# A graph network kernel: far rows padded with zeros, gathers of layer 0 at nine points, a smaller DMA scratch

## What was changed

Three things change. A far row takes 256 values of a partition instead of 192; the last 64 are set to zero once, and the low part is multiplied together with them as a stationary of 128 columns over the whole accumulator, instead of 64 columns on one half. In layer 0 gathers are issued at nine points of each batch instead of ten, two at each (three in the first and in the last of these rounds), so that GpSimd is always nine gathers ahead; before, it gained one gather per batch, from none to 24. The scratch for the descriptors of the software DMA is 8192 bytes; before, it was the default.

```diff
-    RELEASES = UNITS
+    RELEASES = UNITS - 1
+    LEAD = FJ // 2
+    assert FJ % RELEASES == 0 and (FJ + LEAD) % RELEASES == 0
...
-        far_rows = sb("far_rows", [P, 2, FJ, PARTS * D], bf16)
+        far_rows = sb("far_rows", [P, 2, FJ, (PARTS + 1) * D], bf16)
...
-                    far_rows[:, g % 2, j, :], None, parts_d[layer],
+                    far_rows[:, g % 2, j, 0:PARTS * D], None, parts_d[layer],
...
             for g in range(BATCHES - 1):
+                rows = FJ if 0 < g < BATCHES - 2 else FJ + LEAD
                 for point in range(RELEASES):
                     wait_release(g, point)
-                    for n in range(gathered, min(gathered + (2 if point < RELEASES - 1 else 1), BATCHES * FJ)):
+                    for n in range(gathered, gathered + rows // RELEASES):
                         gather_rows(*divmod(n, FJ))
-                        gathered = n + 1
+                    gathered += rows // RELEASES
...
+            nc.vector.memset(far_rows[:, :, :, PARTS * D:(PARTS + 1) * D], 0.0).then_inc(zeros_ready, 1)
...
+                if g == 0:
+                    pe.wait_ge(zeros_ready, 1)
                 for j in range(FJ):
                     nc.tensor.matmul(acc_ps(g, at), far_rows[:, g % 2, j, 0:2 * D], far_masks[:, g % 2, j, :],
                                      start=(j == 0), stop=False)
                 for j in range(FJ):
-                    side = j % 2 * D
-                    last = nc.tensor.matmul(acc_ps(g, at)[side:side + D, :], far_rows[:, g % 2, j, 2 * D:3 * D],
-                                            far_masks[:, g % 2, j, :], start=False, stop=(j >= FJ - 2))
+                    last = nc.tensor.matmul(acc_ps(g, at), far_rows[:, g % 2, j, 2 * D:4 * D],
+                                            far_masks[:, g % 2, j, :], start=False, stop=(j == FJ - 1))
                 last.then_inc(far_summed, 1)
...
-    nc = _bacc.Bacc("TRN2", target_bir_lowering=False, num_devices=1)
+    nc = _bacc.Bacc("TRN2", target_bir_lowering=False, num_devices=1, dynamic_dma_scratch_size=8192)
```

More of the change, by code:

```diff
@@ L351, in gnn_kernel @@
         narrowed = sem("narrowed")
+        zeros_ready = sem("zeros_ready")
         attr_kept = sem("attr_kept")
```

## The computation

```python
def conv(h, W, b):
    m = jnp.concatenate([h[dst], h[src], edge_attr], axis=1) @ W + b
    return jax.ops.segment_sum(m, dst, num_segments=n_nodes)
h = jax.nn.relu(conv(x, W1, b1))        # x: (12500, 64), edge_attr: (212500, 16)
h = jax.nn.relu(conv(h, W2, b2))
return conv(h, W3, b3)                  # then x = _layernorm(x + this)
```

## The kernel as it stood

| | before |
|---|---|
| median of 3 runs | 2756.51 us (2753.72 to 2757.9) |
| profiled execution, its time | 2753.63 us |
| profiled execution, its span | 2751.7 us |
| TensorE busy | 2529.1 us (92%) |
| VectorE busy | 1914.3 us (70%) |
| ScalarE busy | 2010.0 us (73%) |
| GpSimd busy | 1668.9 us (61%), of which the gathers 1617.1 us |
| mean granted TensorE clock | 0.982 |
| chain that ended last | PE 68%, POOL 21%, issue 6%, DVE 3% |

### One profiled run, no edit

How to read it: one execution, slowest core, us unless ns; L and a number is a source line. 1 busy time by engine, 2 the same in 40 slices (tenths; PEclk the granted TensorE clock), 3 DMA queues, 4 the chain that set the end, 5 groups by cost and what they waited for, 6 DMA issues and landing times.

```text
span 2751.7 us, 53486 instructions
## 1 busy us (share of the span) xinstructions
PE 2529.1 (92%) x19203; PEld 1736.4 (63%) x19203; DVE 1914.3 (70%) x4349; ACT 2010.0 (73%) x2852; POOL 1668.9 (61%) x1391
## 2 busy tenths in 40 slices
PE   1599999999999999999999999999997888888887
PEld 0155555555555555555566777777766777777776
DVE  6999999999999999999853333333333555555554
ACT  5698899899899899898614555555556777777776
POOL 5245455454445345345347777777757777777776
PEclk9699999999999999999999999999998999999999
DMA  4443443443533533533557777777775777777774
GB/s 97 117 156 114 166 144 115 175 136 113 184 125 118 188 116 119 189 114 125 199 186 267 253 262 249 261 255 253 259 248 193 242 244 231 244 243 243 240 243 120
DMA packets 257349, 519.43 MB, mean 189 GB/s; under 512 B 153953, under 2 KB 189783, under 8 KB 253888
## 3 DMA queue, kind: packets, MB, share of 16 engines
q1 hardware_dynamic: 152596, 299.50, 33.0%
q10 hardware_dynamic: 57404, 146.14, 14.1%
q0 software_dynamic: 47088, 70.34, 9.5%
HBM read 361.98 MB, written 153.81 MB: 187 GB/s over the span
## 4 chain that ended last, share of the span: by engine, by line
PE 68%; POOL 21%; issue 6%; DVE 3%; ACT 1%; DMA 1%; POOLq 0%; SPq 0%; ACTq 0%; DVEq 0%
POOL far_rows L872 21%; PE ps L1600 21%; PE ps L1571 14%; PE ps L1629 12%; PE ps L1615 9%; PE ps L1648 3%; PE ps L1700 2%; PE ps L1661 2%; PE ps L1701 2%; PE ps L1665 1%; PE ps L1686 1%; PE ps L1675 1%; ACT blocks L955 1%; DVE is_key L1243 0%; DMA far_rows<-in_dst 0%
## 5 line engine op out<-in xcount | busy, mean ns | idle before, releaser
L872 POOL DMA_INDIRECT far_rows<-parts,far_src x1350 | 1617.1, 1198 | 1035.8 <-issue 419.8
L955 ACT ACTIVATE blocks<-ps 128x505 fp8e4<-128x505 f32 x1875 | 1116.9, 758 | 127.7 <-PE ps L1571 124.9
L1020 ACT CAST spread<-blocks 125x1500 fp32r<-125x1500 fp8e4 x517 | 735.4, 1443 | 350.8 <-PE ps L1615 315.6
L1600 PE MATMUL ps<-blocks,parts 125*128 125x375 fp8e4 x3560 | 936.9, 325 | 4.1 <-ACT blocks L955 2.4
L1484 DVE CAST spread<-blocks 125x1500 fp32r<-125x1500 fp8e4 x468 | 449.1, 960 | 672.9 <-PE ps L1615 669.2
L1571 PE MATMUL ps<-is_key,is_low 128*128 128x505 bf16 x1875 | 700.5, 383 | 31.3 <-DMA w_own<-in_L_gnn_W 14.1
L1243 DVE TENSOR_SCALAR is_key<-from_one,parts 128x500 bf16<-128x500 f16 x1875 | 603.2, 353 | 1.8 <-PE ps L1571 1.0
L1615 PE MATMUL ps<-spread,halves_last 125*128 125x376 f32 x2500 | 499.6, 347 | 88.3 <-ACT spread L1020 84.1
L1615 PEld LDWEIGHTS ps<-spread,halves_last 125*128 125x128 f32 x2500 | 422.2, 191 | 139.8 <-ACT spread L1020 126.6
L1600 PEld LDWEIGHTS ps<-blocks,parts 125*128 125x128 bf16 x3560 | 320.8, 99 | 258.7 <-issue 44.6
L1629 PE MATMUL ps<-blocks,parts 125*64 125x375 fp8e4 x3560 | 356.3, 328 | 0.0
(11 more groups left out here) (146 smaller groups left out, 1556.6 us busy)
## 6 DMA issues: line engine op xcount, KB each, us to landing
blocks<-counts SPq DMA_DIRECT2D x250, 937.5 KB
counts<-blocks ACTq DMA_DIRECT2D x25, 4687.5 KB
far_rows<-parts,far_src POOLq DMA_INDIRECT x1350
far_masks<-far_masks_kept SPq DMA_DIRECT2D x50, 281.2 KB, 3.0
attr_stage<-in_edge_attr SPq DMA_DIRECT2D x125, 88.0 KB
far_masks_kept<-far_masks SPq DMA_DIRECT2D x25, 281.2 KB, 12.3
h_rows<-rows ACTq DMA_DIRECT2D x49, 128.0 KB
own_sb<-attr_sums ACTq DMA_DIRECT2D x49, 95.7 KB
```

The source lines that it names most:

```text
L872: nc.gpsimd.indirect_dma_start(far_rows[:, g % 2, j, :], None, parts_d[layer], bass.IndirectOffsetOnAxis(ap=far_src[:, g % BATCHES, j:j + ...
L955: nc.scalar.activation(blocks[:, b % 2, :, n * W:(n + 1) * W], build[:, c % BUILD, 0:COLS].rearrange("p (t w) -> p t w", w=W), ACT.Copy, s ...
L1020: nc.scalar.copy(spread[0:L, u % SPREAD_RING, :, 0:DENSE], counted(g, t, T)).then_inc(act_spread, 1)
L1600: nc.tensor.matmul(acc_ps(g), parts[0:L, layer % 2, whole_tile(layer, t), 0:2, :].rearrange("p k d -> p (k d)"), moving, start=alone, stop ...
```

## Forecast, written ahead of the run

The prediction took TensorE to bound layers 0 and 1 and GpSimd's gathers layer 2. Its terms, 12.8 + 12.8 + 1 + 1 = 27.6 us more, gave 2784 us, range 2767 to 2797 us.

## On the chip

New time over old: 1.0066, so slower.

The kernel after takes 2774.39 us as the median of 8 runs (2771.17 to 2779.37), the kernel before 2756.39 us in 8 runs beside it (2753.72 to 2757.95). The ratio is 1.0066, 95% interval [1.0055, 1.0077]: 18.0 us slower.

What follows compares the result with a forecast made beforehand.

Steps and rivals of the forecast that it cites:

- the price of a wide low run: Low parts, every batch: 1.13 us instead of 0.62 us, 0.51 us more; 25 times in layer 0 and in layer 1, +12.8 us each.
- layers 0 and 1 are bound by TensorE: Layers 0 and 1: TensorE is the busy engine, within 7 us of 1050 us in layer 0, so both pay the longer run.
- layer 2 absorbs nearly all of it: Layer 2: TensorE waits 18.2 us for landed far rows, so most of 0.51 us per batch disappears; 1 us allowed.
- the nine points of layer 0 buy nothing: Layer 0: new release points gain nothing, since TensorE never waited for far rows there; all 22.1 us of such waits lie later.
- the gathers keep their 1.2 us: Gathers on GpSimd: their number is the same and each is expected to stay at 1.2 us.
- 1 us for clearing the zeros: Clearing the zeros of the padded far rows: adds 1 us.
- The way to the other side: Layer 2: cheaper gathers, 0.1 us off each of 450, take 45 us away, ending about 2739 us; chance of faster 0.12.

## Afterwards

### Why the prediction was right, and which terms were off

The forecast was 27.6 us more, and 18.0 us more were measured. The direction and the mechanism were right; the largest term, the price of a wide low run, was too high.

**The main cause.** The kernel became 18 us slower because the low parts of the far rows lost their side-by-side execution. Before, neighbouring matmuls of 64 columns wrote alternate halves of the accumulator, and 18 of them took 0.62 us, 34 ns each. Padded to 128 columns the 18 take 1.03 us, 57 ns each. With the low parts alone put back to 64 columns the kernel took 2758.67 us, beside 2755.84 us for the kernel before; with the whole change it took 2774.39 us. With 64 columns kept but nearly all of them on one half, it took 2781.72 us, 24.8 us more than before: the alternation is what made them cheap. By the Trainium skill, TensorE: Matmul & The Clock Gate, Part 3, matmuls with small stationaries run at once when their outputs lie in different column groups of the array; it gives a measured 2.38 times for three groups of 32 columns. The runs here agree in kind: for two halves of 64 columns they give 1.09 / 0.62 = 1.76 times.

**Predicted: slower, since layers 0 and 1 are bound by TensorE and each batch pays the longer low run.** Right. A batch grew from 51.140 to 51.545 us in layer 0 and from 25.582 to 25.846 us in layer 1, and both fell back (51.137 and 25.62 us) with the low parts alone put back.

**Predicted: 0.51 us per batch, 12.8 us in each of the two layers. Mis-sized.** The trace gives 0.405 us in layer 0 (25 x 0.405 = 10.1 us) and 0.264 us in layer 1 (25 x 0.264 = 6.6 us), 16.7 us where 25.6 us were forecast. The price of a wide run was taken from the high and middle parts, 1.13 us in the chain; but in these layers that run follows matmuls with narrow stationaries, and its step of the chain includes the change from narrow to wide. As many wide matmuls behind a wide run take 1.03 us. The prediction also took the matmuls behind the low parts as unchanged. In the chain of layer 1 they get cheaper when they no longer follow a narrow run: before, the low run took 0.62 us (from 2025.48 us) and the four float32 matmuls behind it 0.88 us (from 2026.09 us); after, 1.03 us (from 2019.19 us) and 0.74 us (from 2020.21 us). 0.41 us more in the low run and 0.14 us less in the four float32 matmuls behind it are 0.27 us, which is the 0.264 us of the batch. With the low parts narrow but on one half that refund was absent (0.88 us), and there the batch grew by the full 0.47 us of its run. The ends of matmuls in a profile are modelled, so the same sum from starts alone: the high and middle run goes from 1.13 to 1.04 us, the low run from 0.62 to 1.00 us, the four behind from 0.79 to 0.77 us, together again 0.27 us. What the forecast missed is thus that padding also takes away two changes of width in each batch, and the time they cost. In layer 0 the four matmuls behind give back 0.10 us as well, but the next six take 1.13 us instead of 1.03 us, so that the batch pays the full 0.41 us; what takes it back there was not found out.

**Predicted: layer 2 absorbs nearly all of it, 1 us left.** Right in the whole time: with wide low parts in layer 2 alone the kernel took 2758.96 us, 0.3 us more than with none. In the kernel before GpSimd's gathers set the pace there, 26.8 us a batch, and TensorE has idle time. The 18.2 us of waits for far rows hold two long ones, 3.4 and 8.0 us, at the start of the layer, and not one; the others stay at 1.0 us or below. The forecast had the longer low run vanish in these waits. In fact a batch without a fall of the clock took about 26.6 us with wide low parts, 0.2 us less than with narrow ones, in all three profiled kernels that have them; why it got shorter was not found out.

In the profiled execution of the kernel after the clock fell often in this layer. Windows around one of its batches, and one piece of its chain (start us, us, what), show it; where the clock stays up, 16 such matmuls take 3.0 us:

```profile
2500.00:2510.00 10.00, 8.47 (x55) 7.92 (x53) 4.66 (x6) 8.51 (x7) 7.86 (x8) 1.00 0.70 241
2510.00:2520.00 10.00, 8.25 (x38) 7.48 (x36) 6.03 (x12) 5.86 (x5) 7.87 (x8) 0.83 0.74 241
...
2515.62 5.37 PE ps L1620 x20
```

In the second window the granted clock averages 0.83, that is, TensorE runs at 1.2 GHz and not 2.4 GHz for a part of it. Batches of this execution that hold such a fall take 27.7 to 28.1 us, most others 26.6 us. In 2180 to 2740 us it has eight such falls and the execution of the kernel before has one, and its layer 2 is 6.3 us longer. That most likely is why this execution, 2780.26 us, lies above the median of 2774.39 us; the 0.3 us of the whole-time comparison was measured on 11 runs of each kernel and is the better figure. The width of the low parts does not by itself bring the falls: the profiled executions with wide low parts in layer 2 had 8, 2 and 0 of them, those with narrow ones 1, 2, 3 and 4. The one with none, which had wide low parts in all layers and the ten points of before, took 645.9 us for its layer 2, against 645.4 us before. TensorE was busy 8.5 of 10 us before the fall shown, and as much in the same stretch of the kernel before, where the clock stayed at 1.00. What makes it fall was not tried.

**Predicted: the nine points of layer 0 buy nothing, and the gathers keep their 1.2 us.** Right. The points alone gave 2756.55 us, ratio 1.0007 [0.9997, 1.0016], and the wide low parts with the ten points of before gave 2775.11 us against 2774.39 us. A gather averages 1209 ns after and 1198 ns before.

**Predicted: 1 us for clearing the zeros.** The clearing took 1.0 us of VectorE. No term was set for the 27 gathers that are now issued in the first batch. The first far sum came 3.6 us later than before, but this start differs much from one profiled execution to the next: 181.5, 181.9, 182.9 and 184.0 us with the nine points, and 180.3, 180.7 and 182.3 us with the ten points, where 19 gathers are issued in the first batch. So how the delay divides between gathers, clearing and chance is not shown. The whole times are the better measure: the points alone cost 0.7 us, and all of the change but the wide low parts 2.8 us. The sum of terms is then 10.1 + 6.6 + 0.3 + 2.8 = 19.8 us where 18.0 us were measured; the remaining 1.8 us are not settled. The smaller scratch was never run by itself; it is inside the 2.8 us.

**The way to the other side, cheaper gathers through the 512-byte pitch or the smaller scratch, did not happen:** with both in place and the low parts narrow the kernel was not faster than before, and layer 2 took 645.3 us between its first and last far sum against 645.4 us.

### What to carry to other kernels

A stationary of 64 columns is not half wasted if its neighbours write the other half of the accumulator: keep them alternating, and don't pad them to full width for tidiness on an engine that sets the pace. When a run of matmuls is priced from a neighbouring run of the same shape, look at what stands ahead of each, and at what the run behind will gain or lose: here the float32 matmuls behind the low parts gave back 0.14 us of the 0.41 us in layer 1. Price a change per stage: the same 10 us of TensorE work cost 10 us in layer 0, 7 us in layer 1 and nothing that could be measured in layer 2.

### What the runs showed of the hardware

- Matmuls of 64-column stationaries on alternate halves, with 125 moving columns and the granted clock at 1.00, start in pairs: about 4 ns within a pair and 49 to 55 ns from one pair to the next (the first 75 ns), 18 in 0.62 us. On the same half they start about 57 ns apart, and so do those of 128 columns. The 18 on the same half take 1.09 us and the 18 wide ones 1.03 us, so narrow without alternating is dearer than wide, but not because of the pace inside the run: what is longer are the steps where the width changes, at its ends.
- The records of weight loads average 112 ns for 64 columns and 99 ns for 128. By the Trainium skill, TensorE: Matmul & The Clock Gate, section "Weight-path perf modes", the faster weight load is on for 128 bf16 columns, and these two rows agree in direction. The 57 ns between starts are the same for both widths on one half, so the longer load did not slow the matmuls inside a run.
- A change of width costs time at the seam. In layer 1 the first narrow matmul starts 148 ns after the last wide one, where the next wide one would start after 56 ns. From the start of the last low matmul to that of the second float32 matmul behind it are 424 ns behind a narrow run and 285 ns behind a wide one. In the chain, 18 wide matmuls take 1.13 us behind narrow ones and 1.03 us behind wide ones, and four float32 matmuls 0.88 us against 0.74 us.
- A single fall of the granted clock (0.83 over 10 us) lengthened a batch of layer 2 by about 1.2 us with wide low parts (27.8 against 26.6 us) and by about 0.8 us in the kernel before (27.6 against 26.8 us).
